# First stage of a state-space mixer reordered: SiLU moved into the scan's copy, table work shifted from VectorE to ScalarE, kernel rows summed later

**Trace summary.** One profiled execution on the slowest core, in us unless ns is written; L12 is line 12 of the kernel. 1 busy time (PEld: TensorE's weight loads), 2 busy tenths in 40 slices (PEclk: granted clock), 3 DMA queues, 4 the chain that ended last, 5 costly groups with the idle time before them and its releaser, 6 DMA issues.

```text
span 325.4 us, 8099 instructions
## 1 busy us (share of the span) xinstructions
PE 268.4 (82%) x2225; PEld 241.3 (74%) x2225; DVE 178.3 (55%) x580; ACT 190.0 (58%) x518; POOL 122.4 (38%) x131
## 2 busy tenths in 40 slices
PE   4999997399934999999999999600999888888881
PEld 1788885388823888888889999600998888888881
DVE  2899999946240344444432755750255565555653
ACT  6797424543999566555566565200567766666661
POOL 3000000000041777777720377773034434344434
PEclk9999999779985999999999999855799999999997
DMA  6611110089000899998015851145355656665510
GB/s 192 258 33 34 32 32 1 2 247 301 2 16 0 235 265 268 269 260 255 0 34 157 229 172 54 51 129 180 101 167 171 195 147 191 184 187 167 169 35 1
DMA packets 58005, 44.13 MB, mean 136 GB/s; under 512 B 4575, under 2 KB 50017, under 8 KB 57714
## 3 DMA queue, kind: packets, MB, share of 16 engines
q1 hardware_dynamic: 54690, 38.39, 40.9%
q0 software_dynamic: 2272, 4.27, 3.8%
q10 hardware_dynamic: 1008, 1.06, 1.0%
HBM read 38.14 MB, written 6.01 MB: 136 GB/s over the span
## 4 chain that ended last, share of the span: by engine, by line
PE 50%; DVE 22%; ACT 10%; issue 8%; POOL 4%; DVEq 3%; DMA 2%; ACTq 0%; SPq 0%; POOLq 0%
PE banks L1303 8%; PE banks L1174 8%; PE banks L1292 6%; PE banks L1181 6%; PE banks L1247 4%; PE banks L1131 4%; PE banks L1191 4%; POOL dispatched_rows L508 3%; PE banks L1195 3%; DVE X L781 3%; DVE BR L877 3%; DVEq L308 2%; PE banks L1230 2%; ACT Z L725 2%; PE banks L1245 2%
## 5 line engine op out<-in xcount | busy, mean ns | idle before, releaser
L1131 PE MATMUL banks<-Wx,XT 128*128 128x256 f32 x256 | 64.7, 398 | 6.7 <-DVE TR L919 4.7
L1131 PEld LDWEIGHTS banks<-Wx,XT 128*128 128x128 f32 x256 | 51.2, 201 | 16.3 <-issue 5.8
L526 POOL DMA_INDIRECT out<-X x39 | 38.3, 983 | 61.8 <-DVE X L1086 53.9
L472 POOL TENSOR_TENSOR Wx<-BR,RE 128x384 f32 (+1 forms) x32 | 48.5, 1516 | 22.4 <-PE banks L1174 22.4
L1303 PE MATMUL banks<-BR,Z 128*128 x312 | 43.4, 282 | 9.9 <-ACT Z L725 8.9
L1303 PEld LDWEIGHTS banks<-BR,Z 128*128 128x128 f32 x312 | 38.0, 192 | 13.6 <-issue 13.4
L725 ACT ACTIVATE Z<-banks,BR 128x128 f32<-128x128 f32 x156 | 43.9, 361 | 1.9 <-PE banks L1292 1.7
L1292 PE MATMUL banks<-Z 128*128 128x128 f32 x312 | 43.1, 283 | 0.2 <-ACT Z L708 0.2
L1292 PEld LDWEIGHTS banks<-Z 128*128 128x128 f32 x312 | 39.6, 199 | 0.4 <-issue 0.4
L508 POOL DMA_INDIRECT dispatched_rows<-TR,CR x32 | 30.9, 964 | 23.4 <-DVE CR L1029 15.2
L1174 PEld LDWEIGHTS banks<-RE,Wx 128*128 128x128 f32 x192 | 29.9, 198 | 10.7 <-issue 10.7
(11 more groups left out here) (189 smaller groups left out, 467.0 us busy)
## 6 DMA issues: line engine op xcount, KB each, us to landing
TR<-kernel_rows SPq DMA_DIRECT2D x32, 512.0 KB, 4.3
Z<-w SPq DMA_DIRECT2D x39, 256.0 KB, 3.0
X<-dispatched_rows SPq DMA_DIRECT2D x39, 66.0 KB, 2.6
XT<-hidden_t SPq DMA_DIRECT2D x10, 256.0 KB, 3.9
RE<-decay_and_turns SPq DMA_DIRECT2D x2, 1024.0 KB, 5.2
BR<-w SPq DMA_DIRECT2D x8, 256.0 KB, 3.0
out<-X POOLq DMA_INDIRECT x39, 2.9
XT<-hidden_t ACTq DMA_DIRECT2D x2, 256.0 KB, 3.8
```

Source lines behind the costliest of these rows:

```text
L472: nc.gpsimd.tensor_tensor(BC[:, k, 0:LAGS, :].rearrange("p m (r n) -> p m r n", r=2), Btab[:, :, :, :, one].rearrange("p m r n g -> p m r ...
L526: pool.indirect_dma_start(out_rows, bass.IndirectOffsetOnAxis(XS[:, n % ROWS_RING, TOKEN_COL:TOKEN_COL + 1].bitcast(U32), 0), F[:, slot, : ...
L1131: mm(bank[X_BANKS[k]][:, j * CHAN:(j + 1) * CHAN], XT[:, slot, at:at + CHUNK], Wx[:, tap, :], start=(tap == 0), stop=(tap == TAPS - 1))
```

**Timings so far.**

| what | value |
|---|---|
| time, median of 3 runs | 327.74 us (326.93 to 329.77) |
| the profiled execution's own time | 327.16 us |
| its span in the trace | 325.4 us |
| TensorE matmul busy | 268.4 us, 82% of the span |
| ScalarE busy | 190.0 us, 58% |
| VectorE busy | 178.3 us, 55% |
| GpSimd busy | 122.4 us, 38% |
| granted TensorE clock over the span | 0.93 of full speed |
| first group of the scan starts on TensorE | 102.38 us |
| memory traffic in the slices of the scan, where the ring is being refilled | 255 to 269 GB/s |

**Task.**

```python
# hidden_states: (8, 512, 128); 256 channels, 8 states each
xz = einsum('bld,ed->bel', hidden_states, W_in)
x, z = split(xz, 2, axis=1)
x = depthwise_conv_4_taps(x, conv_w)
x = silu(x + conv_b[None, :, None])
dt = exp(log_dt); A = -exp(log_A_real) + 1j * A_imag; dtA = dt[:, None] * A
Ct = (C_re + 1j * C_im) * (exp(dtA) - 1.0) / A
k = 2.0 * einsum('hn,hnl->hl', Ct, exp(dtA[:, :, None] * t)).real
y = long_causal_convolution(x, k) + x * D[None, :, None]
y = y * silu(z)
mixed = einsum('bhl,dh->bld', y, W_out)
...   # layer norm, then gate, experts and layer norm
```

**Modification.** The eight `silu_x` instructions are gone; `group_input`, which copied a group's x, now applies SiLU as it copies, for each of 32 groups. Of the three `state_decay` exponentials the one of lag 2 is made at the start, as soon as the decay rates are there; the other two stay late. The 32 lines of the output table's phase (`c_turns`) are written by ScalarE (scale and bias in one instruction) where VectorE wrote them; VectorE keeps the rounding and the subtraction (`c_fraction`). VectorE's order of work is changed: all `state_turns` stand ahead of the copy of the kernel rows. TensorE sums the kernel rows after 13 steps of the projection where it did so after 10, and the waits of the later steps on the copy of the rows are moved accordingly.

```diff
                 act.wait_ge(s_ct, half + 1)
                 nc.scalar.activation(part, part, ACT.Sin, scale=TWO_PI).then_inc(s_cs, 1)
+            def c_turns(half):
+                act.wait_ge(s_phi, 1)
+                for g in range(half * 16, half * 16 + 16):
+                    last = nc.scalar.activation(turnsC[:, g, :], jrow[:, :], ACT.Identity, scale=sm[:, TURNS, g:g + 1],
+                                                bias=sm[:, PHI, g:g + 1])
+                last.then_inc(s_cl, 1)
+
             keep_z(0, 0)
+            act.wait_ge(s_rowl, 32)
+            state_decay(2)
+            c_turns(0)
+            keep_z(0, 1)
+            c_turns(1)
+            keep_z(0, 2)
+            keep_z(0, 3)
             c_decay(range(EARLY, GROUPS))
-            for k in range(1, 4):
-                keep_z(0, k)
+            keep_z(1, 0)
+            act.wait_ge(s_const, 3)
             c_sines(0)
-            keep_z(1, 0)
+            keep_z(1, 1)
             c_sines(1)
-            keep_z(1, 1)
             keep_z(1, 2)
-            act.wait_ge(s_const, 3)
-            act.wait_ge(s_rowl, 32)
             state_sines(0)
             keep_z(1, 3)
             keep_z(2, 0)
+            keep_z(2, 1)
             state_sines(1)
-            keep_z(2, 1)
             keep_z(2, 2)
             keep_z(2, 3)
             keep_z(3, 0)
             state_sines(2)
-            for lag in (2, 1, 0):
+            keep_z(3, 1)
+            act.wait_ge(s_bw, LAGS * 6)
+            for lag in (1, 0):
                 state_decay(lag)
-
-
-
-            def silu_x(r, rows):
-                part = X[:, r * T_SLOTS * GH:(r + 1) * T_SLOTS * GH, :].rearrange("p c (q b) -> p (c q) b", b=BATCH)[:, :, rows]
-                nc.scalar.activation(part, part, ACT.Silu).then_inc(s_x, 1)
-
-            act.wait_ge(s_xb, PAIRS - 4)
-            for r in range(GROUPS // T_SLOTS):
-                silu_x(r, slice(0, BATCH - 2))
-            for k in range(1, 4):
+            for k in range(2, 4):
                 keep_z(3, k)
-            act.wait_ge(s_xb, PAIRS)
-            silu_x(0, slice(BATCH - 2, BATCH))
+
             def group_input(r, k):
                 g = r * 2 + k
                 wait_past(act, s_tm, g - 1)
-                nc.scalar.activation(XG[:, k, :, :], X[:, bass.ds(g * GH, GH), :], ACT.Copy).then_inc(s_xg, 1)
+                nc.scalar.activation(XG[:, k, :, :], X[:, bass.ds(g * GH, GH), :], ACT.Silu).then_inc(s_xg, 1)
             def group_product(r, k):
                 g = r * 2 + k
...
                 later_first = backwards(k, CHUNK - 1, 2)
                 nc.scalar.activation(YT[:, k, :].rearrange("p (j u) -> p j u", j=2), later_first, ACT.Copy).then_inc(s_yt, 1)
-            act.wait_ge(s_x, GROUPS // T_SLOTS + 1)
+            act.wait_ge(s_xb, PAIRS)
             for k in range(2):
                 group_input(0, k)
-            for r in range(1, GROUPS // T_SLOTS):
-                silu_x(r, slice(BATCH - 2, BATCH))
-            act.wait_ge(s_x, 2 * (GROUPS // T_SLOTS))
             act.wait_ge(s_z, PAIRS)
             def gate_silu(r):
...
             done(ts(v(T1), v(QQ), 0.0, None, ALU.is_lt))
             reflect(T1, 0.0)
             dve.wait_ge(s_const, 1)
-            done(ts(v(PHI), v(PHI), phase[:, :], None, ALU.add))
+            ts(v(PHI), v(PHI), phase[:, :], None, ALU.add).then_inc(s_phi, 1)
             dve.wait_ge(s_hyp, 1)
             done(tt(v(AMP), v(T4), v(DEN), ALU.mult))
...
             tt(at, v(AMP).rearrange("p (a b) -> p a b", b=4).unsqueeze(3).to_broadcast([P, GROUPS // 4, 4, GH]),
                mask16[:, 0:GH].unsqueeze(1).unsqueeze(1).to_broadcast([P, GROUPS // 4, 4, GH]), ALU.mult).then_inc(s_sel, 1)
-            def c_turns(half):
-                for g in range(half * 16, half * 16 + 16):
-                    last = ts(turnsC[:, g, :], jrow[:, :], sm[:, TURNS, g:g + 1], sm[:, PHI, g:g + 1], ALU.mult, ALU.add)
-                done(last)
-                part, whole = turnsC[:, half * 16:half * 16 + 16, :], wholeC[:, half * 16:half * 16 + 16, :]
+            def c_fraction(half):
+                dve.wait_ge(s_cl, half + 1)
+                wait_past(dve, s_ct, half)
+                part, whole = turnsC[:, half * 16:half * 16 + 16, :], wholeC
                 done(ts(whole, part, MAGIC, MAGIC, ALU.add, ALU.subtract))
                 tt(part, part, whole, ALU.subtract).then_inc(s_ct, 1)
...
                 dve.wait_ge(s_cs, half + 1)
                 tt(Ctab[:, part, :], Ctab[:, part, :], turnsC[:, part, :], ALU.mult).then_inc(s_c, 1)
-            c_turns(0)
-            bias(0, 1)
-            bias(0, 2)
-            c_turns(1)
-            bias(0, 3)
-            dve.wait_ge(s_ct, 2)
             dve.wait_ge(s_rowl, 32)
             state_turns(0, 0)
             state_turns(0, 1)
+            bias(0, 1)
+            bias(0, 2)
+            state_turns(0, 2)
+            c_fraction(0)
+            bias(0, 3)
+            bias(1, 0)
+            state_turns(0, 3)
+            c_fraction(1)
+            bias(1, 1)
+            bias(1, 2)
             c_table(0)
-            bias(1, 0)
-            state_turns(0, 2)
+            bias(1, 3)
             c_table(1)
-            bias(1, 1)
-            state_turns(0, 3)
-            bias(1, 2)
             dve.wait_ge(s_c, 2)
             state_turns(1, 0)
             state_turns(1, 1)
-            bias(1, 3)
+            bias(2, 0)
             state_turns(1, 2)
-            bias(2, 0)
+            bias(2, 1)
             state_turns(1, 3)
-            bias(2, 1)
+            bias(2, 2)
+            state_turns(2, 0)
+            state_turns(2, 1)
+            bias(2, 3)
+            state_turns(2, 2)
+            state_turns(2, 3)
+            bias(3, 0)
             dve.wait_ge(s_const, 2)
...
                   .then_inc(s_kx, 1)
             dve.wait_ge(s_kx, 2)
             tt(Kx[:, :, CHUNK - 1], Kx[:, :, CHUNK - 1], dskip[:, :], ALU.add).then_inc(s_kx, 1)
-            state_turns(2, 0)
-            state_turns(2, 1)
-            bias(2, 2)
-            state_turns(2, 2)
-            bias(2, 3)
-            state_turns(2, 3)
-            for k in range(4):
+            for k in range(1, 4):
                 bias(3, k)
...
                 pe.wait_ge(s_xt[slot], (batch // A_BATCH + 1) * 16)
                 wait_past(pe, s_xb, n - 3)
                 wait_past(pe, s_z, n - 3)
-                if k >= 2 and i == 2:
-                    pe.wait_ge(s_kx, 2)
+                if i == 3 and k >= 2:
+                    pe.wait_ge(s_kx, k - 1)
                 for j in range(2):
                     chunk = k % 2 * 2 + j
                     for tap in range(TAPS):
...
             pe.wait_ge(s_wx, 2)
             pe.wait_ge(s_pad, 1)
             steps = [(i, k) for i in range(4) for k in range(4)]
-            for i, k in steps[:10]:
+            for i, k in steps[:13]:
                 project(i, k)
-            pe.wait_ge(s_xb, 8)
+            pe.wait_ge(s_xb, 12)
             pe.wait_ge(s_sel, 1)
             pe.wait_ge(s_c, 2)
             for q in range(4):
...
                         last = mm(bank[4 + half][strip * 32:strip * 32 + 32, 0:CHUNK], Sel[:, g, :], Ctab[:, g, 0:CHUNK],
                                   start=(q == 0), stop=(q == 3))
             last.then_inc(s_kp, 1)
-            for i, k in steps[10:]:
+            for i, k in steps[13:]:
                 project(i, k)
```

More of the change, by code:

```diff
@@ L100, in build @@
         turnsC = BR[:, 0:GROUPS * KLEN].rearrange("p (g j) -> p g j", g=GROUPS)
-        wholeC = BR[:, GROUPS * KLEN:2 * GROUPS * KLEN].rearrange("p (g j) -> p g j", g=GROUPS)
+        wholeC = BR[:, GROUPS * KLEN:GROUPS * KLEN + 16 * KLEN].rearrange("p (g j) -> p g j", g=16)
         Tring = TR[:, :].rearrange("p (s h u) -> p s h u", s=T_SLOTS, h=GH)
@@ L228, in build @@
         s_ce = sem("c_decay_ready")
+        s_cl = sem("c_turns_laid_out")
+        s_phi = sem("c_phase_ready")
         s_ct = sem("c_turns_ready")
@@ L238, in build @@
         s_xb = sem("x_biased")
-        s_x = sem("x_ready")
         s_xg = sem("group_input_ready")
```

**Predicted.** TensorE was taken to bound the first part of the stage ahead of the scan, ScalarE its second, and TensorE the scan. Savings of 8.5, 6.7 and about 1 us made 16 us: 311.5 us expected, between 308 and 318.

**Effect.** Run time went down by 5.1%.

The changed kernel takes 312.23 us (median of 10 runs, 308.63 to 313.33); the kernel before took 328.37 us in the 10 runs measured with it (326.93 to 329.77). The ratio is 0.9493, 95% interval 0.9455 to 0.9531: 5% faster, about 16 us. The profiled execution took 312.1 us and has a span of 310.4 us.

The account below looks back on a forecast made before the run.

Parts of the forecast that it names:

- The projection: First stage on TensorE: both waits around the kernel rows go, and slow matmuls behind the second; 8.5 us off.
- The gap: Between last projection and scan: a copy of z, a table load and a SiLU remain; 3.2 us instead of 9.9.
- The lines on ScalarE: First stage: ScalarE takes over 32 lines at about 0.3 us each, its queue staying ahead of TensorE's need.
- 1 us for the first groups: Start of the scan: about 1 us saved because no SiLU is left beside the first groups.
- the way to a slower kernel: Scan: SiLU in every group makes ScalarE late, 0.6 us on each of 32 groups, 19 us, giving 331; slower 0.03.
- The Toeplitz tiles: Ahead of the scan: the tiles start loading some 8 us later than before, still well ahead of it.
- its two main terms: First stage: 8.5 us off the projection and 6.7 us off the gap before the scan.

**Why the prediction was right.**

The main cause of the measured 16 us is that TensorE lost its idle time ahead of the scan, with the slow matmuls behind part of it: it started the first group at 86.82 us instead of 102.38, with the same matmuls. The idle time was in two places.

- **The projection, 8.81 us.** The prediction said that both waits around the kernel rows (1.94 and 4.74 us) would go, since three steps still follow the rows and the next needs no copy, with nearly 2 us more because TensorE would no longer run slow behind the second: 8.5 us in all. Measured: the last projection ends at 83.64 us instead of 92.45, and the eight matmuls behind the rows take 2.00 us instead of 3.75. In the kernel before with the rows summed after 13 steps and VectorE's copy of them moved to match, ScalarE's program and VectorE's load as they were, the projection ended at 84.00 us, and the kernel took 321.31 us, ratio 0.9786.
- **The gap, 6.75 us.** Predicted: a copy of z, a table load and a SiLU, 3.2 us instead of 9.9. Measured: 3.18 instead of 9.93. With the in-place SiLU put back in the changed kernel the gap was 7.89 us and the kernel took 317.89 us. With the SiLU moved alone in the kernel before, it took 322.09 us, ratio 0.9819, and the waits of 1.94 and 4.76 us stayed.
- **ScalarE's shorter tail belongs to the gap as well.** The changed kernel with the in-place SiLU back starts its first group at 91.43 us; the kernel before with only the sum moved, at 95.01. By their traces ScalarE comes to the SiLU's table load at 81.35 us instead of 84.08 (two decays instead of three in a row, begun 0.84 us earlier), and one copy of z fewer stands behind it (1.77 us instead of 2.62): 2.73 and 0.85 make the 3.58. That the early decay is what did it is read from these traces; it was not undone alone.
- **The late sum was enough, but it was not the only cure.** The prediction gave both waits to the place of the sum. The runs show that VectorE's new order and lighter queue take away most of them too. The changed kernel with only the sum put back ended its projection at 85.66 us, 6.79 of the 8.81 us still won, and took 315.37 us (no wait ahead of the rows, 2.54 us behind them). With the lines back on VectorE instead it took 313.14 us, not to be told from the change. With both put back it took 319.70 us (5.14 us behind the rows). Even then the wait of 1.94 us stayed away: VectorE's bias of the eighth step starts at 52.37 us there, in the changed order, and at 56.29 before the change. The order was not undone alone.
- **The lines on ScalarE cost no time, but were mis-sized.** The prediction took them at about 0.3 us; 16 of them took 6.27 us, 0.39 each. It did not matter. Before the change ScalarE had idle stretches of 2.08, 4.52 and 10.20 us there; now it has none marked from 17.4 to 56.7 us, and TensorE never waited for it before the gap. The Trainium skill, "ScalarE: Activation LUTs", section "What ACT_TABLE_LOAD costs", says that each per-partition pointer operand of an activation adds about 93 ns; the trace agrees: 18 exponentials of the same width with a pointer as scale took 5.36 us, 0.30 each, and the lines, which have a pointer as bias as well, 0.39.
- **The term that was not there: 1 us for the first groups.** The prediction expected the scan to run faster at its start with no SiLU beside it. The third group began 5.24 us after the first before the change and 5.11 us after it, so 0.13 us came of it. In both kernels the first group runs at the lower clock (granted 0.50 before, 0.52 after); ScalarE's SiLU beside it was not the limit.
- **The scan itself.** The prediction took the replacing of a copy by a SiLU as free, and named as the way to a slower kernel that 0.6 us more in each of 32 groups would make ScalarE late. It was free: 408 ns for a group in both kernels, and from the first group to the last pair of transposes it took 65.1 us before (102.38 to 167.5) and 65.0 after (86.82 to 151.8). The Toeplitz tiles, said to load some 8 us later and still well ahead, were issued 9.1 us later, from 75.44 us on; TensorE never waited for one.

The mechanism of the prediction holds: its two main terms, 8.5 and 6.7 us, measured 8.81 and 6.75, which makes 15.56 at the start of the scan. That its total of 16 us meets the difference of the medians, 16.1, so closely is in part luck. The 1 us for the first groups was 0.13, the changed kernel's trace loses 0.6 us behind the scan, and the two traced executions differ by 15.0 us.

**What to carry to other kernels.**

Read the idle time of the limiting engine before a serial stage, and price each wait apart: here waits of 6.7 us inside the projection and 9.93 us at its end had different causes, and curing only one left the other standing (moving the sum alone lengthened the gap to 11.01 us). When a result must go through two engines before the first can continue, put later independent work of the first engine between. In the changed kernel with both of its cures undone (projection ending at 90.85 us), the later sum took 7.04 us off the projection and the lighter queue of the second engine 5.19. Two parts that each seem worth little when undone alone (2.0 and 0.2 us) can cover for each other; undo them together (7.2 us) before calling either useless. And look at what the gain used up: the first eight Toeplitz tiles were all issued 26 us ahead of the scan before, and now the eighth only 1 us ahead.

**What the runs showed of the hardware.**

After short waits TensorE came back at different clocks. The windows view (stretch in us, length, busy us and instructions of each engine, then the granted clock, DMA share and GB/s) shows stretches right behind a wait, each of one execution. The kernel before, after 1.94 us:

```profile
57.40:59.40 2.00, 2.00 (x64) 1.75 (x64) 2.00 (x2) 1.47 (x2) 0.00 (x0) 1.00 0.04 8
```

The changed kernel with the rows summed early, after 2.54 us:

```profile
59.50:63.50 4.00, 3.98 (x19) 3.54 (x20) 2.34 (x3) 1.63 (x1) 0.00 (x0) 1.00 0.32 102
```

The changed kernel, after 3.18 us:

```profile
86.80:89.00 2.20, 2.18 (x18) 2.05 (x22) 0.81 (x2) 0.79 (x3) 0.64 (x2) 0.52 1.13 340
```

The kernel before, after 4.74 us:

```profile
64.10:68.10 4.00, 3.93 (x9) 3.21 (x10) 2.65 (x5) 3.42 (x3) 0.00 (x0) 0.50 0.31 100
```

1.00 is 2.4 GHz and 0.50 is 1.2 GHz. So of the waits that the change removed, the first (1.94 us) cost only itself, the second nearly 2 us more (3.75 us for eight matmuls instead of 1.89). Behind the gap of 3.18 us that is left the first group still runs at the lower clock: its six matmuls take 1.67 us where those of later groups take 0.88.

The second thing not expected is the price of the lines. Sixteen of them on VectorE before, then sixteen on ScalarE in the changed kernel, with 18 exponentials of the same width beside them:

```profile
21.40 4.19 DVE L877 TENSOR_SCALAR BR<-RE 128x129 f32<-128x129 f32 x16
```
```profile
21.84 6.27 ACT L581 ACTIVATE BR<-RE 128x129 f32<-128x129 f32 x16
...
36.78 5.36 ACT L547 ACTIVATE CR<-RE 128x129 f32<-128x129 f32 x18
```

That is 0.26 us a line on VectorE and 0.39 on ScalarE. The move was to the slower engine for this work, and harmless because that engine had the time.
